# Moving weight preparation, first loads and the last tile between phases and engines

**Profiler page.** How to read it: one execution, slowest core, us unless ns; L and a number is a source line. 1 busy time by engine, 2 the same in 40 slices (tenths; PEclk the granted TensorE clock), 3 DMA queues, 4 the chain that set the end, 5 groups by cost and what they waited for, 6 DMA issues and landing times. The chain is left out here.

```text
span 2733.9 us, 83044 instructions
## 1 busy us (share of the span) xinstructions
PE 2640.4 (97%) x31126; PEld 2185.2 (80%) x31126; DVE 1664.2 (61%) x3532; ACT 1462.1 (53%) x3837; POOL 1328.7 (49%) x1732
## 2 busy tenths in 40 slices
PE   7997999999999999998799999999999999999997
PEld 6786778888888888886688888888888888888885
DVE  4536554555445544544367777777777777777765
ACT  3333344433443344333576676766676776676672
POOL 3443221122112211223477767777767777767764
PEclk9998999999999999999899999999999999999998
DMA  4434122111211121111101111111110111111100
GB/s 143 131 110 143 50 97 75 61 61 61 76 62 61 61 71 67 61 54 59 58 27 60 51 49 49 35 49 61 49 49 35 49 49 60 49 35 49 49 25 31
DMA packets 88080, 169.06 MB, mean 62 GB/s; under 512 B 17680, under 2 KB 17680, under 8 KB 87472
## 3 DMA queue, kind: packets, MB, share of 16 engines
q1 hardware_dynamic: 87984, 167.76, 18.6%
HBM read 118.25 MB, written 49.48 MB: 61 GB/s over the span
## 5 line engine op out<-in xcount | busy, mean ns | idle before, releaser
L1337 ACT ACTIVATE stage<-bank,b_shift,b_q_inv 128x121 f32<-128x121 f32 x1024 | 451.8, 467 | 73.8 <-DVE b_shift L1468 73.8
L382 POOL TENSOR_TENSOR a_kv_prev<-a_kv_sum,a_own_head 128x132 f32<-128x132 f32 x128 | 54.6, 447 | 708.7 <-DVE a_kv_sum L514 520.9
L1217 POOL TENSOR_TENSOR stage<-stage,b_inv 128x484 f32<-128x484 f32 x256 | 251.9, 993 | 250.6 <-DVE b_inv L1477 250.4
L1348 ACT ACTIVATE b_pt<-bank 121x512 f32<-121x512 f32 x256 | 139.8, 600 | 196.5 <-PE bank L1506 196.5
L1337 ACT ACTIVATION_READ_ACCUMULATOR stage<-bank,b_shift,b_q_inv 128x1 f32 x1024 | 224.3, 219 | 0.0
L213 PE MATMUL bank<-b_wq_hi,xt_hi 128*128 128x512 f32 x512 | 214.5, 419 | 0.0
L1235 POOL TENSOR_TENSOR b_q_inv<-b_q_sum,half 128x16 f32<-128x16 f32 x64 | 213.6, 3338 | 0.0
L213 PE MATMUL bank<-wo_hi,b_ot_hi 128*128 128x512 f32 x512 | 212.9, 416 | 0.0
L213 PE MATMUL bank<-b_wq_hi,xt_lo 128*128 128x512 f32 x512 | 203.2, 397 | 0.0
L213 PE MATMUL bank<-wo_hi,b_ot_lo 128*128 128x512 f32 x512 | 202.3, 395 | 0.0
L213 PE MATMUL bank<-wo_lo,b_ot_hi 128*128 128x512 f32 x512 | 202.2, 395 | 0.0
(11 more groups left out here) (198 smaller groups left out, 7580.3 us busy)
## 6 DMA issues: line engine op xcount, KB each, us to landing
x_t<-in_x_cols SPq DMA_DIRECT2D x64, 256.0 KB, 2.6
x_in<-in_x SPq DMA_DIRECT2D x64, 256.0 KB, 2.9
a_x_res<-in_x SPq DMA_DIRECT2D x64, 256.0 KB, 3.4
x_scratch<-a_x_out SPq DMA_DIRECT2D x64, 256.0 KB, 2.0
x_in<-x_scratch SPq DMA_DIRECT2D x64, 256.0 KB, 2.7
b_x_res<-x_scratch SPq DMA_DIRECT2D x64, 256.0 KB, 2.9
out<-b_y_out SPq DMA_DIRECT2D x64, 256.0 KB, 2.1
keys_scratch<-c_kt SPq DMA_DIRECT2D x16, 488.0 KB, 6.1
```

The costliest lines, as they stand in the source:

```text
L1217: pool.tensor_tensor(prob[:, t.pair, slots, 0:KEYS], prob[:, t.pair, slots, 0:KEYS], inv[:, t.pair, slots].unsqueeze(2).broadcast_to([P, 4 ...
L1337: act.activation(prob[:, t.pair, n, 0:KEYS], heads.bank(t, f"sim{g}")[:, (n - 4 * g) * KPAD:(n - 4 * g) * KPAD + KEYS], ACT.Exp, bias=shif ...
L1348: act.activation(pt[0:KEYS, 4 * j:4 * j + 4], tr.bank(t, f"pt{j}")[0:KEYS, :].rearrange("p (h c) -> p h c", h=4), ACT.Copy).then_inc(pt_do ...
```

**Timings so far.**

| what | value |
|---|---|
| median of 3 runs | 2738.56 us (2734.58 to 2738.62) |
| the profiled execution | 2735.56 us |
| its span in the profile | 2733.9 us |
| PE busy | 2640.4 us, 97% |
| PEld busy | 2185.2 us, 80% |
| DVE busy | 1664.2 us, 61% |
| ACT busy | 1462.1 us, 53% |
| POOL busy | 1328.7 us, 49% |

**Task.**

```
x = x + linear_attention(layernorm(x), Wq, Wk, Wv, Wp, bp)          # 16 heads of 32, causal in chunks of 128
k, v = split(ctx @ Wkv); k = l2norm(k) * k_scale                    # 16 heads of 64, a null key and value in front
q = l2norm((layernorm(x) * g_norm) @ Wq) * q_scale
o = layernorm((softmax(q k^T * 8) v) @ Wout) * g_out
x = x + o
xd = mx_quantize(layernorm(x)); wd = mx_quantize(ffn_weight)        # blocks of 32, FP6 grid
x = x + xd @ wd^T + ffn_bias
```

**Change tried.** In the context phase, the first 1 MB row block of Wkv is loaded, split and multiplied in four pieces of 512 columns. Context tiles are loaded one step sooner. The last four context tiles are unrolled where a loop of one turn ran them. The column means of the linear weights come after the first projection of a step on TensorE and no longer before it. The feed-forward weight is loaded at context step 12 and quantised on VectorE in steps 13 to 16, in buffers that the column sums had used, where the first linear steps loaded and quantised it before.
In the cross phase, the tiles of x are loaded one step sooner in the first steps and the loads of two constant rows come later; the low part of the query weight is made half on GpSimd and half on VectorE, one step later; q_sum has two buffers; the last tile's gain, residual sum and dequantisation run on VectorE; and in one of the last steps VectorE takes a subtraction after the statistics. Cut to its core:

```diff
     c = context(eng)
-    unrolled(c, BATCH, 0, WARM)
-    turns(eng, c, BATCH)
+    unrolled(c, BATCH, 0, BATCH)
     a = linear(eng)
...
-                sp.wait_ge(context["w_lo_done"], 2 * KT)
-                sp.dma_start(wf_raw.rearrange("p (t n) -> p t n", t=4), w_ffn.rearrange("(t p) n -> p t n", p=P)).then_inc(wf_loaded, 16)
+                sp.wait_ge(context["w_lo_done"], context["w_lo_last"])
                 sp.dma_start(wo_raw[0].rearrange("p (k n) -> p k n", k=4), wo_v[:, 0:4]).then_inc(wo_loaded[0], 16)
...
-            if s.base is None and s.off == 3:
-                quantise_weight(2)
-                quantise_weight(3)
...
-            if s.base is None and s.off == 2:
-                dve.wait_ge(context["proj_full"], 4 * BATCH)
-                dve.wait_ge(wf_loaded, 16)
-                quantise_weight(0)
-                quantise_weight(1)
...
-                pe.wait_ge(wf_scale_done, 2 * i + 2)
+                pe.wait_ge(context["wf_scale_done"], 2 * i + 2)
...
+    PIECES = 4
+    PIECE = 2 * INNER // PIECES
+    FFN_LOAD = 12
+    wf_raw = w_raw[:, 0]
+    wf_scale = col_sum[:, 0:3 * NQ].rearrange("p (a n) -> p a n", a=3)
+    wf_q8 = col_sum[:, P:P + E // 4].bitcast(F8)
...
         load_context(Tile(None, 0, BATCH))
-        for k in range(KT):
+        for n in range(PIECES):
+            sp.dma_start(w_raw[:, 0, PIECE * n:PIECE * n + PIECE], wkv_v[0][:, PIECE * n:PIECE * n + PIECE]).then_inc(first_loaded[n], 16)
+        for k in range(1, KT):
             if k >= 2:
-                sp.wait_ge(w_lo_done, k - 1)
+                sp.wait_ge(w_lo_done, row(k - 2))
...
-            t = s
-            if t.exists() and t.after(1):
+            t = s + 1
+            if t.exists():
                 if t.after(2):
                     sp.wait_ge(lo_done, t.count(1, -1))
                 load_context(t)
+            if s.base is None and s.off == FFN_LOAD:
+                sp.wait_ge(w_lo_done, row(2 * KT - 1))
+                sp.dma_start(wf_raw.rearrange("p (t n) -> p t n", t=4), w_ffn.rearrange("(t p) n -> p t n", p=P)).then_inc(wf_loaded, 16)
             t = s - LP
...
-        for k in range(KT):
-            act.wait_ge(w_loaded[k % 2], 16 * (k // 2 + 1))
+        for n in range(PIECES):
+            cols = slice(PIECE * n, PIECE * n + PIECE)
+            act.wait_ge(first_loaded[n], 16)
+            act.activation(w_hi[:, 0, cols], w_raw[:, 0, cols], ACT.Copy).then_inc(w_hi_done, 1)
+        for k in range(1, KT):
+            act.wait_ge(w_loaded[k % 2], loads(k))
             act.activation(w_hi[:, k], w_raw[:, k % 2], ACT.Copy).then_inc(w_hi_done, 1)
         act.wait_ge(rows_filled, 2)
...
         context_low(Tile(None, 0, BATCH))
-        for k in range(KT):
-            dve.wait_ge(w_hi_done, k + 1)
+        for n in range(PIECES):
+            cols = slice(PIECE * n, PIECE * n + PIECE)
+            dve.wait_ge(w_hi_done, n + 1)
+            dve.tensor_tensor(w_lo[:, 0, cols], w_raw[:, 0, cols], w_hi[:, 0, cols].bitcast(F32), ALU.subtract).then_inc(w_lo_done, 1)
+        for k in range(1, KT):
+            dve.wait_ge(w_hi_done, row(k))
             dve.tensor_tensor(w_lo[:, k], w_raw[:, k % 2], w_hi[:, k].bitcast(F32), ALU.subtract).then_inc(w_lo_done, 1)
...
+            if s.base is None and FFN_LOAD < s.off <= FFN_LOAD + 4:
+                quantise_weight(s.off - FFN_LOAD - 1)
+
+        def quantise_weight(i):
+
+            part = wf_raw[:, E * i:E * i + E]
+            if i > 0:
+                dve.wait_ge(wf_scale_done, 2 * i)
+            else:
+                dve.wait_ge(col_mean_full, CENTRED)
+                dve.wait_ge(wf_loaded, 16)
+            quantise(dve, part, wf_q8[:], wf_scale, wf_scale_step, lambda m: 4 * i + m, dve_passed, wf_scale_done)
+            dve.wait_ge(wf_scale_done, 2 * i + 1)
+            dve.tensor_tensor(part.rearrange("p (b c) -> p b c", c=QB), wf_q8[:].rearrange("p (b c) -> p b c", c=QB),
+                              wf_scale[:, 1].unsqueeze(2).broadcast_to([P, NQ, QB]), ALU.mult).then_inc(wf_scale_done, 1)
 
...
-                pe.wait_ge(w_lo_done, k + 1)
+                if k > 0:
+                    pe.wait_ge(w_lo_done, row(k))
                 for n, name in enumerate(names):
+                    if k == 0:
+                        pe.wait_ge(w_lo_done, n + 1)
...
-            if s.base is None and s.off - 3 in NEXT_LOADS[:CENTRED]:
-                column_mean(NEXT_LOADS.index(s.off - 3))
...
+                    if n == 0 and s.base is None and s.off - 3 in NEXT_LOADS[:CENTRED]:
+                        column_mean(NEXT_LOADS.index(s.off - 3))
...
-    q_sum = sb("b_q_sum", [P, HEADS])
+    q_sum = sb("b_q_sum", [P, 2, HEADS])
...
         def late_loads():
 
-            sp.wait_ge(linear["x_out_done"], NTILES)
-            for p in range(2):
-                sp.wait_ge(linear["stored"][p], 16 * NTILES // 2)
             sp.dma_start(g_row[:], g_out.partition_broadcast(P)).then_inc(consts_loaded, 16)
             sp.dma_start(b_row[:], b_ffn.partition_broadcast(P)).then_inc(consts_loaded, 16)
 
         def step(s):
             if s.base is None and s.off == 1:
                 first_loads()
-            if s.base is None and s.off == 4:
-                late_loads()
-            t = s
-            if t.exists() and t.after(2):
-                if t.base is None and t.off < 4:
-                    sp.wait_ge(linear["stored"][t.pair], 32)
+            if s.base is None and s.off == LA:
+                sp.wait_ge(linear["x_out_done"], NTILES)
+                for p in range(2):
+                    sp.wait_ge(linear["stored"][p], 16 * NTILES // 2)
+            early = s.base is None and s.off <= LA
+            t = s + 1 if early else s
+            if t.exists() and t.after(2) and not (early and s.off == LA):
+                if early:
+                    sp.wait_ge(linear["stored"][t.pair], 16 * (t.off // 2 + 1))
                 sp.wait_ge(xn_done, t.count(1, -1))
                 sp.dma_start(x_in[:, t.pair], x1[t.row()]).then_inc(x_loaded[t.pair], 16)
             t = s - LA
@@ -1134,6 +1163,8 @@
                 if t.after(2):
                     sp.wait_ge(x2_done, t.count(1, -1))
                 sp.dma_start(x_res[:, t.pair], x1[t.row()]).then_inc(res_loaded[t.pair], 16)
...
+                if s.base is None and s.off == LA:
+                    late_loads()
...
-            if s.base is None and s.off == 0:
-                query_weight_low()
+            if s.base is None and s.off == 1:
+                for k in range(2):
+                    pool.wait_ge(wq_scaled, k + 1)
+                    pool.wait_ge(wq_hi_done, k + 1)
+                    pool.tensor_tensor(wq_lo[:, k], wq_raw(k), wq_hi[:, k].bitcast(F32), ALU.subtract).then_inc(wq_lo_done[0], 1)
             probabilities(s - LS, 0)
             quant_rstd(s - LU)
             probabilities(s - LS, 1)
             output_rstd(s - LO)
             x2_with_bias(s - LU)
             t = s - LO
-            if t.exists():
+            if t.exists() and not last(t):
...
-            if t.exists():
+            if t.exists() and not last(t):
...
-            if not t.exists():
+            if not t.exists() or last(t):
...
+            if t.exists() and last(t):
+                dve.wait_ge(o_norm_done, NTILES)
+                dve.wait_ge(consts_loaded, 32)
+                dve.tensor_tensor(o_norm[:], o_norm[:], g_row[:], ALU.mult).then_inc(o_gain_done, 1)
+                dve.wait_ge(o_gain_done, NTILES)
+                dve.wait_ge(res_loaded[t.pair], t.halves(16, 16))
+                dve.wait_ge(f_norm_done, NTILES - 2)
+                dve.wait_ge(x2_bias_done, NTILES - 2)
+                dve.tensor_tensor(x2[:, t.pair], o_norm[:], x_res[:, t.pair], ALU.add).then_inc(x2_done, 1)
...
+                if last(t):
+                    dve.wait_ge(f_q8_done, NTILES)
+                    dve.wait_ge(tr.full, tr.filled(t - 2, "xd"))
+                    dve.tensor_tensor(xd[:, t.pair].rearrange("p (b c) -> p b c", c=QB), f_q8[:].rearrange("p (b c) -> p b c", c=QB),
+                                      f_scale[:, 1].unsqueeze(2).broadcast_to([P, NQ, QB]), ALU.mult).then_inc(xd_done, 1)
...
+            if s.base is None and s.off == 1:
+                for k in range(2, KT):
+                    dve.wait_ge(wq_scaled, k + 1)
+                    dve.wait_ge(wq_hi_done, k + 1)
+                    dve.tensor_tensor(wq_lo[:, k], wq_raw(k), wq_hi[:, k].bitcast(F32), ALU.subtract).then_inc(wq_lo_done[1], 1)
...
-            if t.after(1):
-                dve.wait_ge(q_inv_done, t.count(1))
-            dve.reduce_sum(q_sum[:, 8 * j:8 * j + 8], q_sq[:].rearrange("p (h d) -> p h d", d=D2), AX.X).then_inc(q_sum_done, 1)
+            if t.after(2):
+                dve.wait_ge(q_inv_done, t.count(1, -1))
...
```

(49 more changed lines are left out.)

12 lines of the change are left out of this document (7 added, 5 removed).

**After the run.** Change in run time: -0.97%.

| | before | after |
|---|---|---|
| median | 2736.57 us (4 runs) | 2709.35 us (4 runs, 2708.2 to 2709.98) |
| profiled execution | 2735.56 us | 2708.84 us |
| its span | 2733.9 us | 2707.0 us |
| PE busy | 2640.4 us | 2637.1 us |
| PE idle (span less busy) | 93.5 us | 69.9 us |

Both medians are of runs made side by side. The kernel became 27.2 us faster: the ratio is 0.9903, with a 95% interval from 0.9891 to 0.9915. TensorE's idle time fell by 23.6 us and its busy time by 3.3 us, though the number of its matmuls is the same (31126). The slow clock's cost, PE's busy time multiplied by one less the granted clock and summed over windows of 4 us, fell from 24.3 to 20.6 us, which accounts for the 3.3 us.

A forecast was written before the change was run, and what follows sets the result against it. TensorE, busy 97% of the span, was taken to bound the kernel. Gains of 1 + 3 + 8 + 14 + 2 = 28 us, less 3 us for new waits, left 25 us: 2713.5 us, between 2701 and 2727 us.

The forecast's parts named there:

- The bound and the sign: Whole kernel: TensorE bounds it, busy 97% of the span; only part of 93.5 us idle and some clock can return; faster 0.93.
- Linear to cross: Border from linear to cross phase: earlier loads of x and a second q_sum buffer take 11 us of waits, plus 3 us slow clock.
- Slow clock at that border: Border between linear and cross phase: 3 us of slow clock come back, beside 11 us of waits.
- Context to linear: Border from context to linear phase: two quantisations leave the 11.09 us stop, 6 us, and a shorter slow clock gives about 2 us.
- Start: First projection: pieces of Wkv let TensorE begin about 3 us sooner, but the last row block still ends it; counted 1 us.
- Context phase: Column means in the context phase: 4.1 us of waiting, almost none once behind a projection; 3 us won.
- End: Last tiles: moving the last of five dequantised-tile stops to VectorE saves two slow GpSimd passes, 2 us.
- new waits in place of old ones: Whole kernel: 3 us taken off the sum of 28 us for waits that replace old ones.

**Why the total was right, and which steps were not.**

The forecast was 25 us less, 2713.5 us, and the kernel measured 27.2 us less, 2709.35 us; the kernel before measured 2 us lower beside it than when the forecast was made. The main cause of the measured 27.2 us is the border between the linear and the cross phase: from the last scaled v of the linear phase to the first finished tile the kernel took 151.7 us before and 132.7 after. Of these 19.0 us, 12.1 are TensorE's idle time (28.7 to 16.6 us) and 6.1 are slow clock (11.4 to 5.3 us), which is its busy time multiplied by one less the granted clock, summed over windows of 4 us. With the three edits that act there undone together, the order of the query weight's low part, that of the loads of x, and the second q_sum buffer, the idle time was 28.1 us again and the kernel 14.2 us slower. So the three edits make the idle time. That they make the clock's part is not shown: two further kernels with this border unchanged took 134.0 and 135.6 us there and paid 7.7 and 7.6 us of slow clock, with 16.0 and 17.1 us of idle time. Of the rest of the gain, 6.3 us lie in the context phase.

**The bound and the sign.** The prediction said that TensorE bounds the kernel, that the steady loops hold nothing to win, and that only the phase borders and the clock behind their stops can pay. That was right in the main: the linear loop changed by 0.7 us in 974 and the cross loop by 2.0 us in 1260, and all else lies at the start, at the borders, in the context phase and at the end.

**Linear to cross: forecast 14 us, measured 19.0, and one cause was missed.** The prediction traced 11.9 us of waits for the transposed queries and 3.7 us for the raw queries to late loads of x and a single q_sum buffer, and counted 11 us of idle time for the two. With the loads alone put back the kernel took 2720.83 us, 9.8 us more by the ratios, VectorE waited 7.33 us for x again, and TensorE's idle time at the border rose by 7.2 us. So the loads of x held as a cause. The q_sum buffer added nothing that shows: the loads and the order of the low part, each undone alone, brought 7.2 and 4.5 us of idle time back, and both with the single buffer 11.5. Of the loads, 7.4 us show directly, as the time from the last linear tile to the first score reduction, 9.5 us before and 2.1 after. What the prediction missed is a stop of 7.0 us earlier in the same border, for the first normalised rows. In the kernel before this chain leads to it:

```profile
1263.20 9.33 POOL L1209 TENSOR_TENSOR b_wq_lo<-stage,b_wq_hi 128x1024 fp32r<-128x1024 f32 x4
...
1272.48 1.26 POOL L375 TENSOR_TENSOR a_x_res<-a_x_res,a_bias 128x512 f32<-128x512 f32 x1
1273.84 0.69 DVE L550 TENSOR_TENSOR a_x_out<-bank,a_x_res 128x512 f32<-128x512 f32 x1 [9.56 <-issue]
...
1277.46 1.11 PE L1506 MATMUL bank<-ident,x_t 128*128 128x128 f32 x4 [7.02 <-DVE x_t L1391]
```

GpSimd made the low part of the query weight, which the queries need two steps later, ahead of a 1.26 us add that the last linear tiles needed at once. VectorE, in its fixed order, stood at a_x_out and could not reach the rows that TensorE waited for. With the subtractions put back there the kernel took 2716.32 us, 7.9 us more by the ratios, and the border had 21.1 us of idle time for 16.6. With all four on GpSimd but one step later the border had 17.0 us of idle time and the kernel took 2711.35 us, within its interval of the changed kernel. So the place in the order is the cause, and a gain from the split over two engines is not shown. In the changed kernel two of the four subtractions ran in 2.35 us on VectorE and two in 4.71 us on GpSimd, 2.0 times as long. The Trainium skill, "GPSIMD Engine Reference", section "Engine selection", calls GpSimd about two times slower than VectorE for an elementwise operation with two inputs, and the trace agrees.

**Slow clock at that border: forecast 3 us, measured 6.1.** In the kernel before the granted clock fell to 0.60 over 10 us behind the missed stop, as its busy times by window show (length, PE, PEld, DVE, ACT and POOL, then the granted clock, the share of the DMA engines and GB/s):

```profile
1275.00:1285.00 10.00, 7.54 (x85) 5.92 (x88) 6.57 (x16) 0.60 (x1) 4.14 (x10) 0.60 0.55 154
```

Most of it is not explained by the stops: with all three edits undone the idle time was back, but the slow clock cost 7.6 us, as much as in two kernels without those stops (7.7 and 7.6 us). So the 6.1 us are in part the luck of one execution of each kernel; against those two kernels they would be 3.7 and 3.8 us, near the forecast.

**Context to linear: forecast 8 us, measured 1.4.** This step failed. The long stop fell by 4.0 us, from 11.09 to 7.05, where 6 were counted, PE's idle time in the whole stretch by 3.1 us (17.3 to 14.2), and the slow clock, from which 2 us were to come back, cost 5.3 us for 4.1. The prediction counted two quarters of the quantisation as gone from VectorE's order at the stop, which they were, and took it that the context steps had room for all four. But the fourth quarter runs in context step 16, and the program places that step behind the first two linear steps, that is inside the border. There it stood from 213.08 to 217.7 between two key copies. The key copy behind it started at 218.99 us against 218.58 before, although the context phase had ended 3.8 us earlier. From the product c_k_unit on VectorE to this copy it took 3.7 us before (from 214.91), 7.05 us in the changed kernel (from 211.94) and 3.7 us with the quarter moved (from 208.52 to 212.18), so the quarter cost 3.4 us at this spot. With the quarter moved one step ahead the stretch was 3.3 us shorter, of which 1.7 us were idle time; kernels with this border unchanged differed by 2.1 us there (72.4 to 74.5 us). The whole kernel took 2706.15 us, ratio 0.9896 (0.9879 to 0.9912), so a gain in the total over the changed kernel's 0.9903 is not proven. The rest of the stop, 5.45 us even then, I did not trace to one cause.

**Start: forecast 1 us won, measured 2.5 us lost.** The prediction had the first row block of Wkv in four pieces start TensorE sooner. The sign was wrong. The first matmul came 3.5 us sooner (7.26 for 10.78 us), as forecast, but the last row block of the weights ends the first projection. The prediction took it as coming through the same loads. It does not: four issues hold the queue for 1.91 us where one holds it for 0.49, so the next row block came 1.8 us later, and the last one behind it. Then TensorE, which had started early on work that came in pieces, stopped more often: it waited 7.3 us and then 4.5 us for low weights, where it had waited 10.8 us and then 0.5. The granted clock was 0.83 between 10 and 20 us and 0.83 again in the window of the last row block, as the same view of the kernel after shows:

```profile
20.00:30.00 10.00, 8.10 (x29) 6.19 (x29) 2.86 (x2) 5.44 (x7) 0.70 (x2) 0.83 0.19 49
```

The kernel before has 10.00 us of busy time and a clock of 1.00 in this window. Up to the first v the idle time rose only from 11.3 to 11.8 us, and the slow clock cost 2.4 us where it had cost nothing, so most of the loss is clock. With the first row block loaded and split whole, the first v was evacuated at 24.8 us again, with no slow clock, against 26.0 to 28.4 us in the six profiles with pieces. That kernel took 2707.27 us, whose interval holds the changed kernel.

**Context phase: forecast 3 us, measured 6.3.** The direction was right and the size too small. The column means cost TensorE 4.1 us of waits, and they are all gone, not most of them. A further wait of 2.0 us for the third context tile is gone too; the tiles are now loaded one step sooner, which the prediction had not priced. TensorE's idle time in the phase fell from 6.2 to 0.1 us, and the other 0.2 us of the 6.3 is within what a stretch varies. Neither edit was undone by itself, so this rests on the two traces.

**End: forecast 2 us, measured 1.9 over the cross phase and the end.** From the last score reduction (b_top) to the last output tile it is 3.9 us less, 57.8 to 53.9: the stops for b_xd are four instead of five, 12.1 us instead of 13.9, which is the forecast 2 us, and the slow clock cost 2.4 us there for 5.0. No edit of the end was undone, so this rests on the two traces. The loop in front of it, from the first finished tile to the last score reduction, took 2.0 us more, 1262.4 for 1260.4, with the same 4.0 us of idle time. It was 1261.4 to 1262.4 us with parts of the border between the linear and the cross phase undone, too, so none of those parts makes it. The slow clock cost 3.0 us in it and 1.7 before. What makes the rest is open.

The sum came out because the misses cancel: 6.6 us too much at the first border and 3.5 us at the start, against 5 us too little at the second and 3.3 us in the context phase. That is luck. The 3 us that the prediction took off for new waits in place of old ones had no row behind them, and without them the forecast of 28 us would have been as near.

**What to carry to other kernels.**

Where phases overlap, write down each engine's order of instructions around the border, and look for work that is needed late but stands ahead of work that is needed now: here 9.33 us of preparation on GpSimd, off the critical path by its own need, cost about 8 us through a short add behind it. Moving it one step later was enough for the idle time; a second engine for half of it showed no further gain. A step that the program calls "context step 16" can run behind the next phase's first steps, so place moved work by position in the program and not by its number. A first load cut in pieces starts the first matmul sooner and can still end the first product later, since the pieces' issues stand in the queue ahead of the block that ends it.

**What the runs showed of the hardware.**

An issue of a load on SyncE's queue took the queue about 0.48 us for a 256 KB piece of Wkv (1.91 us for four) and 0.49 us for a 1 MB block of it, so what these pieces cost there went by their number.

A 128x16 tensor_scalar on VectorE took 0.17 us with GpSimd idle (at 182.21 us, with the last quarter moved) and 1.88 us beside a GpSimd product of 128x1024 elements, ending 0.03 us behind it (215.67 and 215.64 us in the changed kernel). In the kernel before, one that started at 217.31 us took 1.35 us and ended 0.03 us behind such a product, too (218.66 and 218.63 us). So work that moves on VectorE is priced by what GpSimd runs at its new place as well.

TensorE ran at its two levels within the first projection of the changed kernel. Behind the granted clock's fall the evacuations of two banks start 1.28 us apart (27.44 and 28.72 us), for three matmuls of 512 columns, 0.427 us each: that is 1.2 GHz. The Trainium skill, "TensorE: Matmul & The Clock Gate", section "Part 1: The HAM clock gate", states 426.7 ns from start to start at 512 columns when the array is cold, and the trace agrees.

The same stops did not cost the same clock: with 28.7 us of idle time at the border the slow clock cost 11.4 us in one profile, and with 28.1 us it cost 7.6 us in another. With 16.6, 17.1 and 16.0 us of idle time, in three kernels with the same instructions at this border, it cost 5.3, 7.6 and 7.7 us. The larger difference, 3.8 us, is my estimate of the spread that a forecast of clock needs at such a border.
